# A graph network's edge loop: larger superblocks for homes 16 to 33, and the window turned through another PSUM bank

## The edit

`SUPERS` becomes six superblocks of four homes, five of two and two of one: 13 in place of 18, and 229 tiles in place of 234. `NEED` and the turns at which rows are built follow from it. The first tiles of the superblocks from home 16 on, and the columns (128 rows each) that must be placed ahead of them:

| before: homes | tile | columns | after: homes | tile | columns |
|---|---|---|---|---|---|
| 16, 17 | 100 | 417 | 16 to 19 | 100 | 463 |
| 20, 21 | 126 | 508 | 20 to 23 | 125 | 553 |
| 24, 25 | 152 | 598 | 24, 25 | 150 | 598 |
| 26, 27 | 165 | 643 | 26, 27 | 163 | 643 |
| 28 | 178 | 665 | 28, 29 | 176 | 687 |
| 30 | 192 | 710 | 30, 31 | 189 | 732 |
| 32 | 206 | 754 | 32, 33 | 202 | 776 |
| 34 | 220 | 797 | 34 | 215 | 797 |
| 35 | 227 | 806 | 35 | 222 | 806 |

The window is transposed into `ps_src` in place of `ps_A`: the transpose waits for the adding of the last tile's source sums, the next superblock's first source sums wait for the window's adding, and the `A` products no longer wait for it. VectorE adds the window behind the building of rows and the first half of the one-hots of its turn instead of ahead of them. Row building starts two tiles earlier in each superblock. The stores of `A` keep their meaning with a simpler rule.

```diff
--- before.py
+++ after.py
@@ -27,7 +27,7 @@
 REGION = UNITS * P
 GROUPS = HOMES // UNITS
 MW = SHIFT + NP
-SUPERS = [tuple(range(4 * s, 4 * s + 4)) for s in range(4)] + [(i, i + 1) for i in range(16, 28, 2)] + [(i,) for i in range(28, 36)]
+SUPERS = [tuple(range(4 * s, 4 * s + 4)) for s in range(6)] + [(i, i + 1) for i in range(24, 34, 2)] + [(34,), (35,)]
 NROWS = GROUPS * NB * REGION
 RW = 64
 ID = 24
@@ -86,12 +86,10 @@
 AHEAD = 9
 STORED = GROUPS - KEPT
 A_ORDER = list(range(STORED, GROUPS)) + list(range(STORED))
+assert STORED == 6 and all(len(SUPERS[s]) == UNITS for s in range(STORED))
 A_HOME = {g: g % KEPT for g in range(STORED, GROUPS)}
 A_HOME.update({g: KEPT + g for g in range(PREFETCH)})
 A_HOME.update({g: A_HOME[A_ORDER[g - PREFETCH]] for g in range(PREFETCH, STORED)})
-
-PIECES = [(g, at, FIRST_OF[SUPERS_OF[g][-1]] + (at + PIECE - 1) * len(SUPERS[SUPERS_OF[g][-1]]) // UNITS)
-          for g in range(STORED) for at in range(0, NB, PIECE)]
 LN1 = [(0, 12), (12, 20), (20, 25)]
 LN2 = [(0, 9), (9, 18), (18, 25)]
 
@@ -404,7 +402,7 @@
         until = min(NBATCH, (NEED[s + 1] if s + 1 < len(SUPERS) else NBATCH) + 3)
         tiles_here = LAST_OF[s] - FIRST_OF[s]
         for n, m in enumerate(range(first, until)):
-            row_turn.setdefault(FIRST_OF[s] + min(tiles_here, 4) + n * max(0, tiles_here - 5) // max(1, until - first), []).append(m)
+            row_turn.setdefault(FIRST_OF[s] + min(tiles_here, 2) + n * max(0, tiles_here - 3) // max(1, until - first), []).append(m)
     assert sorted(m for ms in row_turn.values() for m in ms) == list(range(EARLY_ROWS, NBATCH))
 
     def cells(k):
@@ -508,12 +506,13 @@
             rows_at = placed[at:at + nj * REGION, :].rearrange("(j t u) f -> t j (u f)", j=nj, u=UNITS)
             sp.dma_start(tile[:, k % RT, 0:nj * len(homes), :].rearrange("p (j u) f -> p j (u f)", j=nj),
                          rows_at[:, :, u0 * RW:(u0 + len(homes)) * RW]).then_inc(s_tile[k % RT], 16)
-            if stored < len(PIECES) and PIECES[stored][2] + AHEAD <= k:
-                group, at, last = PIECES[stored]
+            last = stored * PIECE + PIECE - 1
+            if last + AHEAD <= k and last < STORED * NB:
+                group, at = last // NB, last % NB - PIECE + 1
                 sp.wait_ge(s_Ac, last + 1)
                 sp.dma_start(blocks_out[group][:, at:at + PIECE, :], A_in[group % KEPT][:, at:at + PIECE, 0:A_WIDE[group]]).then_inc(s_out_A[group % KEPT], 16)
                 stored += 1
-        assert stored == len(PIECES)
+        assert stored == STORED * NB // PIECE
 
         for r in range(KEPT):
             sp.wait_ge(s_out_A[r], 16 * (NB // PIECE) * sum(g % KEPT == r for g in range(STORED)))
@@ -991,10 +990,10 @@
                     (c0, i0), n = own[0], len(own)
                     if n == 2:
                         to = hid_win[0:HW, i0 * HOME:i0 * HOME + 4 * HOME].rearrange("f (c m) -> f c m", c=2)[:, :, 0:P]
-                        made = ps_A[0:HW, :].rearrange("f (d c m) -> f d c m", d=2, c=2)[:, :, c0, :]
+                        made = ps_src[0:HW, :].rearrange("f (d c m) -> f d c m", d=2, c=2)[:, :, c0, :]
                     else:
                         to = hid_win[0:HW, i0 * HOME:i0 * HOME + P]
-                        made = ps_A[0:HW, c0 * P:(c0 + 1) * P]
+                        made = ps_src[0:HW, c0 * P:(c0 + 1) * P]
                     if odd:
                         dve.wait_ge(s_chain, chain[0])
                     ins = v.tensor_tensor(to, to, made, ALU.add)
@@ -1008,12 +1007,12 @@
             hots(k, 0)
             hots(k, 1)
         for k in range(NT + 3):
-            if k - 3 in LAST_OF:
-                add_window(LAST_OF.index(k - 3))
             for m in row_turn.get(k, ()):
                 build_rows(m)
             if k + 2 < NT:
                 hots(k + 2, 0)
+            if k - 3 in LAST_OF:
+                add_window(LAST_OF.index(k - 3))
             if 1 <= k <= NT:
                 rest_of(k - 1)
             if k + 2 < NT:
@@ -1259,8 +1258,6 @@
             last.then_inc(s_pre, 1)
             if k >= 1:
                 pe.wait_ge(s_Ac, k)
-            if k - 2 in LAST_OF:
-                pe.wait_ge(s_wina, LAST_OF.index(k - 2) + 1)
             w = a_width(s)
             for c, (h, i, jb, j) in enumerate(cells(k)):
                 at = jb * w + h * HOME
@@ -1275,6 +1272,8 @@
             pe.wait_ge(s_hid3, k + 1)
             if k >= 1:
                 pe.wait_ge(s_acc, k)
+            if k == FIRST_OF[s] and s:
+                pe.wait_ge(s_wina, s)
             parts = [hid1[:, k % 3, :, :, :], hid2[:, k % 3, :, :, :], hid3[:, k % 3, :, :, :]]
             for c, (h, i, jb, j) in enumerate(cells(k)):
                 for t in range(PARTS):
@@ -1291,9 +1290,9 @@
 
         def turn_window(s):
             pe.wait_ge(s_winc, s + 1)
-            pe.wait_ge(s_Ac, min(NT, LAST_OF[s] + 2))
+            pe.wait_ge(s_acc, LAST_OF[s] + 1)
             for c in range(len(SUPERS[s])):
-                last = nc.tensor.transpose(ps_A[0:HW, c * P:(c + 1) * P], win_copy[:, c, :], ident[:, :])
+                last = nc.tensor.transpose(ps_src[0:HW, c * P:(c + 1) * P], win_copy[:, c, :], ident[:, :])
             last.then_inc(s_winn, 1)
 
         for k in range(NT + 3):
```

## The computation

```python
def _L0_gnn_ref(x, edge_index, edge_attr, ...):
    past, future = (edge_index[0], edge_index[1])
    x_p, x_f = x[past], x[future]
    flow_fwd = jnp.concatenate([x_f, x_p, edge_attr], axis=1)
    flow_bwd = jnp.concatenate([x_p, x_f, edge_attr], axis=1)
    flow_processed = _mlp(jnp.concatenate([flow_fwd, flow_bwd], axis=0), Wf1, bf1, Wf2, bf2)
    dest = jnp.concatenate([future, past], axis=0)
    flow_total = jax.ops.segment_sum(flow_processed, dest, num_segments=x.shape[0])
    return _mlp(flow_total, Wn1, bn1, Wn2, bn2)

def _L1_gnn_ref(x, W, b, edge_src, edge_dst):
    summed = jax.ops.segment_sum(x[edge_src], edge_dst, num_segments=x.shape[0])
    cnt = jax.ops.segment_sum(jnp.ones_like(edge_dst, dtype=x.dtype), edge_dst, num_segments=x.shape[0])
    neigh_mean = summed / jnp.maximum(cnt, 1.0)[:, None]
    return jax.nn.relu(jnp.concatenate([x, neigh_mean], axis=1) @ W + b)

edge_index = jnp.stack([src, dst])
x = _layernorm(x + _L0_gnn_ref(x, edge_index, edge_attr_16, ...))
x = _layernorm(x + _L1_gnn_ref(x, L1_gnn_W, L1_gnn_b, src, dst))
```

## The kernel as it stood

| | before |
|---|---|
| median of three runs | 1214.82 us (1213.69 to 1217.43) |
| profiled execution: its own time, its span | 1217.43 us, 1214.5 us |
| TensorE matmuls busy | 1020.6 us, 84% |
| VectorE busy | 898.7 us, 74% |
| ScalarE busy | 688.7 us, 57% |
| GpSimd busy | 784.6 us, 65% |
| granted TensorE clock, mean | 0.896 |
| chain that ended last | GpSimd 51%, TensorE 20%, issue 18%, VectorE 6% |

### Profiler output for the unedited kernel

The page is one execution under the profiler, slowest core; times in us unless marked ns, Lnnn a source line. Parts: engine busy times, 40 slices in busy tenths (PEclk is TensorE's granted clock), DMA queues, the critical chain, the costliest instruction groups (busy, mean ns, idle before and its releaser), DMA issues.

```text
span 1214.5 us, 44536 instructions
## 1 busy us (share of the span) xinstructions
PE 1020.6 (84%) x18353; PEld 955.9 (79%) x18353; DVE 898.7 (74%) x3262; ACT 688.7 (57%) x1289; POOL 784.6 (65%) x817
## 2 busy tenths in 40 slices
PE   4684727999967996799999999987899998898896
PEld 3573527999967996799999999987898988895455
DVE  8678877888865785588787888876887888775514
ACT  2530005777755674577777777765677777773110
POOL 2777777777777777777777777777777777500000
PEclk9657557999987997899999999999899999997696
DMA  5571102213211321222312312140222111105170
GB/s 192 160 256 25 31 17 77 67 43 95 75 37 50 87 57 34 71 63 66 76 45 58 104 44 57 34 130 22 48 46 39 35 30 30 34 8 236 47 232 16
DMA packets 145305, 87.27 MB, mean 72 GB/s; under 512 B 79588, under 2 KB 142283, under 8 KB 144712
## 3 DMA queue, kind: packets, MB, share of 16 engines
q1 hardware_dynamic: 117996, 70.54, 20.0%
q0 software_dynamic: 25792, 13.26, 4.8%
q10 hardware_dynamic: 1308, 0.55, 0.2%
HBM read 39.93 MB, written 44.33 MB: 69 GB/s over the span
## 4 chain that ended last, share of the span: by engine, by line
POOL 51%; PE 20%; issue 18%; DVE 6%; ACT 2%; SPq 1%; DMA 1%; POOLq 0%; ACTq 0%; DVEq 0%
POOL placed L557 51%; PE bank L1352 3%; PE bank L1253 3%; PE bank L1257 3%; PE bank L1255 3%; PE bank L1282 1%; PE bank L1234 1%; DVE hot L961 1%; PE bank L1288 1%; ACT hid L658 1%; DVE hid L974 1%; DVE bank L969 1%; PE bank L1336 1%; PE bank L1327 1%; SPq L470 1%
## 5 line engine op out<-in xcount | busy, mean ns | idle before, releaser
L557 POOL DMA_INDIRECT placed<-rows,places x797 | 772.1, 969 | 261.7 <-issue 242.7
L961 DVE TENSOR_SCALAR hot<-number,tile 128x128 bf16<-128x128 uint16 x1800 | 345.5, 271 | 35.8 <-DMA tile<-placed 35.8
L1253 PE MATMUL bank<-V,hotT 128*128 128x128 bf16 x2700 | 301.2, 221 | 0.0
L1255 PE MATMUL bank<-U,hotT 128*128 128x128 bf16 x2700 | 300.7, 221 | 0.0
L1257 PE MATMUL bank<-Cw,rowT 128*128 128x128 bf16 x2700 | 300.4, 221 | 0.0
L969 DVE SCALAR_TENSOR_TENSOR bank<-bank,hid 128x512 f32<-128x512 f32 (+2 forms) x234 | 160.7, 687 | 147.8 <-ACT hid L658 142.8
L648 ACT ACTIVATE hotT<-bank 128x1024 bf16<-128x1024 bf16 (+2 forms) x234 | 230.7, 986 | 42.3 <-PE bank L1234 41.6
L664 ACT ACTIVATE hid<-bank 128x512 bf16<-128x512 f32 (+2 forms) x234 | 135.9, 581 | 174.1 <-DVE bank L969 171.8
L658 ACT ACTIVATE hid<-bank 128x512 bf16<-128x512 f32 (+2 forms) x234 | 137.4, 587 | 99.8 <-PE bank L1257 94.2
L1253 PEld LDWEIGHTS bank<-V,hotT 128*128 128x128 bf16 x2700 | 191.9, 99 | 0.7
L1255 PEld LDWEIGHTS bank<-U,hotT 128*128 128x128 bf16 x2700 | 191.2, 99 | 0.0
(11 more groups left out here) (210 smaller groups left out, 999.3 us busy)
## 6 DMA issues: line engine op xcount, KB each, us to landing
placed<-fill SPq DMA_DIRECT2D x9, 1600.0 KB, 12.6
tile<-placed SPq DMA_DIRECT2D x220, 64.0 KB
placed<-rows,places POOLq DMA_INDIRECT x797
blocks_out<-A SPq DMA_DIRECT2D x20, 490.0 KB
A<-blocks_out SPq DMA_DIRECT2D x4, 2450.0 KB, 13.4
blocks_out<-A SPq DMA_DIRECT2D x10, 540.0 KB
A<-blocks_out SPq DMA_DIRECT2D x2, 2700.0 KB, 14.2
ea_in<-in_edge_attr_dram SPq DMA_DIRECT2D x19, 184.0 KB
```

The lines of the kernel that those rows point to most:

```text
L557: pool.indirect_dma_start(out=placed, in_=rows[:, m % RR, c, :], in_offset=None, out_offset=bass.IndirectOffsetOnAxis(ap=index, axis=0)).t ...
L961: ins = v.tensor_scalar(hot[:, k % RH, side, c, :], number[:, at:at + P], who, None, ALU.is_equal)
L1253: nc.tensor.matmul(to, hotT[:, k % 2, c * P:(c + 1) * P], V[:, j, t, :], start=c == 0 and t == 0, stop=False)
L1255: nc.tensor.matmul(to, hotT[:, k % 2, (n + c) * P:(n + c + 1) * P], U[:, i, t, :], start=False, stop=False)
```

## Forecast, written ahead of the run

GpSimd's column scatter was taken to bound the loop through its gates: tiles 125 and 202 put the sums' end 11 and 19 us behind 1108 us. Taking 13 us more in all gave 1227.5 us, between 1216 and 1238.

## On the chip

Run time went up by 1.3%.

| | before | after |
|---|---|---|
| median | 1214.4 us (1213.69 to 1217.43, 4 runs) | 1230.67 us (1230.63 to 1234.41, 4 runs) |
| ratio to before | | 1.0134, 95% interval 1.0120 to 1.0148 |
| span of the profiled execution | 1214.5 us | 1228.5 us |
| VectorE busy | 898.7 us | 886.5 us |
| ScalarE busy | 688.7 us | 683.0 us |

The kernel is slower by 1.3%, about 16 us, though VectorE and ScalarE have less to do. In `after` line 556 is the scatter, 968 VectorE's one pass per tile (969 before), 1281 and 1287 the two sums.

A forecast was written before the change was run, and what follows sets the result against it.

The forecast's parts named there:

- The gate of homes 20 to 23: Load of tile 125, waiting for 553 scattered columns: over at 735 us, sums ending at 1119 us, 11 us later than before.
- 104 tiles and a refill: Work behind tile 125's load: 373 us for the tiles plus 11 us to refill the pipeline.
- 3.59 us per tile: Pace behind the old last gate, from 41 tiles in 147 us, window turns included, applied to the tiles behind the new gates.
- the five window turns that are saved: Five fewer turns, like the five fewer tiles, were to fall mostly in stretches that wait for columns; no separate size given.
- The gate of tile 202: Pair (32, 33), needing 776 columns: opens at 1019 us, sums end at 1127 us, less if TensorE has hardly run dry.
- The window turn: Turn through the other bank frees TensorE's A products of a wait, at most some 1 us at each of the last three.
- The tail behind the sums: Work after the two sums end: claimed untouched by the change.
- the 13 us: Total slowdown taken for the whole kernel, giving the forecast of 1227.5 us.
- two bounds of 11 and 19 us: How far behind the old sums' end of 1108 us the gates of tiles 125 and 202 put the new end.
- The way to the other side: Turns free, tile 202's gate met with full pipeline: 3.4 us per tile behind it, sums end 1104 us, time 1211 us; faster 0.1.

## Looking back

### Why the prediction was right, and where one step was wrong

The change is 1.3% slower (1214.4 to 1230.7 us) since merging homes 20 to 23 into one superblock makes the loop stop at tile 125 until 553 columns of edges are placed. GpSimd's scatter places one column each 1.27 us in every kernel that was run. In the kernel before the last stop was at tile 165, whose load went out at 847.6 us with 69 tiles to go, in the changed one at tile 125, at 729.5 us with 104 to go. From the landing of that load to the end of the sums it took 258.7 us before and 393.9 us after, 135.2 us more, and the load landed only 118.3 us earlier: the loop ends 16.9 us later. Two kernels that differ only in homes 20 to 23, as two pairs or as one superblock of four (homes 16 to 19 merged in both, all else as before), took 1.0032 and 1.0188 of the time before.

**The gate of homes 20 to 23: right, with the work behind it 10 us too short.** A gate is the point at which a superblock's first tile may be loaded, when all its columns are placed. The prediction let the load of tile 125 be over at 735 us, from the place of the old gate and 1.275 us per column; it started at 729.46 us and was over at 731.3 us, as the scatter ran 3.9 us earlier in this execution (the 553rd column's write started at 726.47 against 730.41 us). (The rate was worked out from 844.5 us for the 643rd column's write, which started at 845.43 us; with that it is 1.269 us, which moves the gate by half a microsecond.) 104 tiles and a refill were to take 384 us and the sums to end at 1119 us; from the landing to the sums' end it took 1125.2 - 731.3 = 393.9 us. The term that was too small is mostly the pace: 3.59 us per tile came from the last homes, in which hardly any rows are built, but from tile 125 to the last pass a step took 3.65 us (375.6 us for 103 steps), as row building stretches steps and the changed window turn adds to it. The landing's way to the first pass took 13.0 us, and 11.3 us in the kernel before. With only the list of superblocks changed the kernel took 1227.8 us, 1.0% over before. With homes 16 to 23 merged but the tail left in single homes it took 1237.8 us, 1.9% over before: no gate behind tile 125 bound there, so this one is enough by itself. The prediction let the five window turns that are saved fall mostly into the waits. Four of them lie behind tile 125, and they count: homes 28 to 33 took 149.9 us one by one in that run and 141.2 us in pairs in the changed kernel. Without these pairs the change would have lost some 9 us more (an estimate from the two figures).

**The gate of tile 202: right as a bound, not binding.** The prediction put it at 1019 us with an end at 1127 us, "less if TensorE has hardly run dry there". Its load went out at 1012.59 us, VectorE used the data at 1017.3 us, and did not wait. It is the gate next in line: in the run with the list alone, whose pipeline got there earlier, VectorE waited 2.3 us for it and the chain ran through it, at a cost of about 0.9 us to the loop.

**The window turn: wrong.** The prediction had the new path free TensorE of a wait of up to 1 us per turn. In the kernel before TensorE's `A` products have no such wait in the trace: at the turn shown below the adding was over at 520.4 us and they came at 521.3 us. In its place the change made one. Row building now starts two tiles into a superblock, in the turn in which VectorE adds the window, and stands ahead of the adding; the source sums now wait for the adding. VectorE's timeline two tiles into homes 20 to 23 (start us, us, instruction), rows being built from L842 to L849 and the window added at L999:

```profile
746.25 0.17 DVE L842 CAST id_f<-src_in 128x23 f32<-128x23 int32 x1
...
748.28 0.54 DVE L849 TENSOR_TENSOR rows<-ea_rest,rows 128x368 bf16<-128x368 f32 x1
748.74 0.73 DVE L960 TENSOR_SCALAR hot<-number,tile 128x128 bf16<-128x128 uint16 x4
749.39 0.86 DVE L999 TENSOR_TENSOR hid_win<-hid_win,bank 65x256 f32<-65x256 f32 x2
750.17 0.69 DVE L968 SCALAR_TENSOR_TENSOR bank<-bank,hid 128x512 f32<-128x512 f32 x1
```

and TensorE beside it, whose window transposes were over at 746.6 us:

```profile
745.93 0.65 PE L1295 MATMUL bank<-ident,win_copy 128*65 128x128 f32 x4 [0.80 <-ACT win_copy L684]
748.43 0.41 PE L1265 MATMUL bank<-hot 128*128 128x128 bf16 x7
750.39 0.52 PE L1281 MATMUL bank<-hid,hot 128*128 128x65 bf16 x12 [1.55 <-DVE hid_win L999]
```

For comparison the kernel before at a turn between two superblocks of four: the adding follows the transposes at once, and the source sums (L1282) follow the `A` products without a gap.

```profile
519.51 0.87 DVE L1000 TENSOR_TENSOR hid_win<-hid_win,bank 65x256 f32<-65x256 f32 x2 [0.25 <-PE bank L1296]
```

```profile
521.32 0.41 PE L1268 MATMUL bank<-hot 128*128 128x128 bf16 x7
521.57 0.52 PE L1282 MATMUL bank<-hid,hot 128*128 128x65 bf16 x12
```

The rows take 746.25 to 748.8 us on VectorE, the sums wait 1.55 us, and the pass of the next tile, late by then, gives the following turn another 0.8 us. The two steps at a turn go from 4.99 + 3.54 to 5.90 + 4.34 us, 1.7 us more. Row building is not free at its old place either: two tiles later it makes the next three steps 5.12 + 3.04 + 3.21 us (homes 20 to 23, with the list alone) in place of 3 x 3.53, 0.8 us more. So the move costs a superblock that builds rows some 0.9 us net. With the new turn and the old superblocks the kernel took 1221.4 us, 0.66% over before; with the rows put back to their old turns, the new bank and VectorE's new order kept, it took 1216.3 us against 1216.1 us of the kernel before measured beside it (ratio 1.0006, interval 0.9996 to 1.0015), no difference. So the row building at that turn is the cost; the bank and the one-hots ahead of the adding together cost nothing that shows. The changed kernel's last pass starts at 1119.9 us, that with the list alone at 1117.1 us, before at 1103.2 us: 2.8 us of the loop's 16.7 us. From tile 125 to the last pass the new turn costs 3.8 us (375.6 against 371.8 us) although it spares the 0.9 us at tile 202; that execution started the stretch 1.1 us earlier, which gives the 2.8 us. These are differences between single executions.

**The tail behind the sums: nearly untouched.** The prediction said untouched. From the last pass to the end of the span it was 111.3 us before and 108.6 us after. The `A` blocks of the merged homes are narrower, as the span of two or four neighbouring homes is shared, and the products of L1 shrink (duration ns min/median/max, first and last start us, shapes; L1352 before, L1351 after):

```profile
L1352 PE MATMUL bank<-A,x1p x225: 329/346/568, 1141.3 to 1190.1; 128*128 128x392 bf16 x50, 128*128 128x432 bf16 x38, 128*128 128x512 bf16 x25
```

```profile
L1351 PE MATMUL bank<-A,x1p x225: 328/330/568, 1158.2 to 1204.5; 128*128 128x392 bf16 x75, 128*128 128x432 bf16 x25, 128*128 128x472 bf16 x13
```

From the first to the last of them it is 48.8 us before and 46.3 us after: 2.5 of the 2.7 us.

**The sum.** 13.9 us from the list of superblocks (its gates, less the turns that it saves), 2.8 us from the turn, 2.7 us back from the tail: 14.0 us of span. The medians lie 16.3 us apart; single executions of one kernel differ by 3 to 4 us, and the profiled one of the kernel before (1217.43 us) was the slowest of its four, so these 14.0 us are rather too few. Where the rest lies is not shown. The forecast of 1227.5 us was 3.2 us low. That it came so near is in part luck: the work behind tile 125 was 9.9 us longer than forecast, and the earlier scatter (3.7 us at the landing) and the shorter tail (2.7 us) took most of that back; and the 13 us were chosen near the lower of two bounds of 11 and 19 us, not worked out. **The way to the other side** (turns free, gate met with a full pipeline, 1211 us) fell at the first gate: VectorE waited 8.1 us for tile 125's data, and the pace behind it stayed above 3.6 us.

The scatter instruction of GpSimd lasts 0.96 us in the profile, but the gate opens only when the write has landed. In the kernel before, the write of the 643rd column starts at 845.43 us and its instruction ends at 846.39 us; the chain counts 2.10 us from its start to its landing, and the load goes out at 847.58 us:

```profile
845.43 0.96 POOL L557 DMA_INDIRECT placed<-rows,places  x1 [0.30 <-issue]
```

In the changed kernel it is 2.99 us from the start of the 553rd column's write to the load of tile 125; in the other kernels the chain counts 2.10 to 4.10 us. The Trainium skill, "Perfetto Trace Analysis", section "DMA Instruction — SWDGE (GPSIMD)", says that the profiler's end of such an instruction is the end of descriptor generation and not of the data's movement; the trace agrees. The Trainium skill, "DMA: Bandwidth & Descriptors", section "Anatomy of one DMA — SWDGE (gpsimd) path", puts the fixed cost of one transfer from GpSimd, setup and completion, at about 2.0 us. The 2.10 us here lie close to that; the 2.99 us and the 4.10 us are above it.

### What to carry to other kernels

When a steady producer feeds a loop that consumes in blocks, list the gates and compute for each: the time at which the producer opens it, plus the work that is left behind it. The largest sum is the end. Take the pace from a stretch with the same side work. A larger block early in the loop can bind hundreds of microseconds ahead of the end, though the consumer waits for its data there only 8 us by the trace. And when a result moves to a later consumer, look at what else the producing engine does in that turn: some 2.5 us of background work ahead of a short operation cost 1.7 us per turn, and two tiles later 0.8 us.

### What the runs showed that I had not expected

- The scatter's start varies by execution: its first indirect write starts between 24.4 and 27.0 us, and its last full column between 1037.1 and 1041.7 us. A gate moved by three columns (3.8 us) can be hidden by that.
- One indirect write ahead of a gate took 4.10 us to land where the last ones ahead of a binding gate took 2.10 to 2.27 us in the kernel before and in five others. Not all of such a delay reaches the end: of the 2.3 us that VectorE waited behind it, about 1.2 us did.
- Merging homes 16 to 19 alone cost 0.32% (0.20 to 0.43%), by a gate 490 us ahead of the loop's last pass.
